# Expert weights staged in bf16 during attention, rows transposed on PE, attention's value products a step later

### What does this kernel compute?

```python
def attn(x, W_Q, W_K, W_V, W_O):            # 16 heads of 64
    Q, K, V = (split_heads(x @ W.T) for W in (W_Q, W_K, W_V))
    attn = jnp.einsum('bhqd,bhkd->bhqk', Q, K) / 8
    probs = jax.nn.softmax(jnp.where(causal, attn, -jnp.inf), axis=-1)
    return merge_heads(jnp.einsum('bhqk,bhkd->bhqd', probs, V)) @ W_O.T

def ffn(x, norm_weight, router_weight, gate_up_weight, down_weight, residual_alpha):
    normed = rmsnorm(x, norm_weight)         # 8 experts, HID = 2816, top 2
    probs = jax.nn.softmax(jnp.einsum('bsd,ed->bse', normed, router_weight), axis=-1)
    topk_w, topk_idx = jax.lax.top_k(probs, 2)
    combine = one_hot_sum(topk_idx, topk_w / topk_w.sum(-1, keepdims=True))
    for e in range(8):
        gate, up = jnp.split(jnp.einsum('bsd,hd->bsh', normed, gate_up_weight[e]), 2, -1)
        moe += combine[..., e, None] * jnp.einsum('bsh,dh->bsd', silu(gate) * up, down_weight[e])
    return x + jnp.clip(residual_alpha, -0.5, 2.0) * moe

x = layernorm(x + attn(x, ...))
x = layernorm(x + ffn(x, ...))
```

### What does the change do?

Four things are changed. In attention the value products of step n - 1 (not n) follow the scores of step n + 1 and the units of step n. GpSimd issues in every second step of attention a DMA from DRAM to DRAM that writes the weights of one chunk as bf16 to `wgub` or `wdnb`, for 12 of the 22 chunks of each of the 8 experts (192 DMAs); the squares of keys and queries are put between them. In the expert tiles these chunks are gathered from the bf16 tables with row indices of their own (`widxs`), the others from f32 as before. And a tile's rows are loaded as they lie, in blocks of 128, and transposed by PE into a PSUM bank, which VectorE copies to `xt`, during the tile before; the ring of gate and up has 18 buffers in place of 20, and the down projection has 3 banks in place of 4.

```diff
-RG = 20
+RG = 18
 RW = 28
 NEV = 3
+TURN_AT = [6, 10, 14, 18]
+STG = [hc for hc in range(HC) if hc % 11 not in (1, 3, 5, 7, 9)]
+NSTG = len(STG)
...
+    wgub = nc.dram_tensor("wgub", [E * NSTG * 128, 2 * D], BF16, kind="Internal").ap()
+    wdnb = nc.dram_tensor("wdnb", [E * NSTG * 128, D], BF16, kind="Internal").ap()
...
+    xrow = [place(f"xrow{i}", [128, D], BF16) for i in range(4)]
...
+    turned = pb[7].bitcast(BF16)
...
+            if n > 0:
+                values(n - 1)
+        values(NQK - 1)
...
+        def turn(r):
+            e.wait_ge(l_row[r % 4], 16 * (r // 4 + 1))
+            if r > 0:
+                e.wait_ge(v_xt, r)
+            for dc in range(8):
+                m = e.transpose(turned[:, dc * 128:(dc + 1) * 128], xrow[r % 4][:, dc * 128:(dc + 1) * 128], idb[:, :])
+            m.then_inc(p_tr, 1)
         e.wait_ge(v_pos, 1)
+        e.wait_ge(l_idb, 16)
+        for r in range(ROWS0[1]):
+            turn(r)
         dn = 0
         for i, (base, n) in enumerate(TILES):
             x = xt[i % 2]
-            e.wait_ge(l_xt[i % 2], 16 * (i // 2 + 1))
+            e.wait_ge(v_xt, ROWS0[i + 1])
...
+                if i + 1 < len(TILES) and hc in TURN_AT[0:TILES[i + 1][1] // 128]:
+                    turn(ROWS0[i + 1] + TURN_AT.index(hc))
...
-                    if dn >= 4:
-                        e.wait_ge(v_ev, dn - 3)
+                    if dn >= 3:
+                        e.wait_ge(v_ev, dn - 2)
                     for hc in range(HC):
                         w = HC * i + hc
                         if tq == 0 and half == 0:
                             e.wait_ge(l_wd[w % RW], 16 * (w // RW + 1))
                             e.wait_ge(v_hid, w + 1)
-                        m = e.matmul(pb[4 + dn % 4][:, :], hid[:, hc * 512 + tq * 128:hc * 512 + (tq + 1) * 128],
+                        m = e.matmul(pb[4 + dn % 3][:, :], hid[:, hc * 512 + tq * 128:hc * 512 + (tq + 1) * 128],
...
+        step(e.scalar_tensor_tensor(widxs.rearrange("p (a b) -> p a b", a=15), tex.unsqueeze(2).to_broadcast([128, 15, NSTG]), float(NSTG * 128),
+                                    cs[:, C_HC:C_HC + NSTG].unsqueeze(1).to_broadcast([128, 15, NSTG]), ALU.mult, ALU.add))
...
+        def turned_out(i, tq):
+            n = TILES[i][1]
+            e.wait_ge(p_tr, ROWS0[i] + tq + 1)
+            if i >= 2:
+                e.wait_ge(p_u, HC * (i - 1))
+            e.tensor_copy(xt[i % 2][:, 0:8 * n].rearrange("p (c t) -> p c t", c=8)[:, :, tq * 128:(tq + 1) * 128],
+                          turned.rearrange("p (c t) -> p c t", c=8)).then_inc(v_xt, 1)
+        for tq in range(4):
+            turned_out(0, tq)
...
+                if i + 1 < len(TILES) and hc in TURN_AT[0:TILES[i + 1][1] // 128]:
+                    turned_out(i + 1, TURN_AT.index(hc))
...
+        def stage(i):
+            ex, k, part = i // (2 * NSTG), i // 2 % NSTG, i % 2
+            r0, r1 = (ex * HC + STG[k]) * 128, (ex * NSTG + k) * 128
+            if part == 0:
+                e.dma_start(out=wgub[r1:r1 + 128, :], in_=wgu[r0:r0 + 128, :]).then_inc(l_stg, 16)
+            else:
+                e.dma_start(out=wdnb[r1:r1 + 128, :], in_=wdn[r0:r0 + 128, :]).then_inc(l_stg, 16)
...
+        for key in ROWS[0:12]:
+            square(key)
+        staged = 0
+        for n in range(NQK):
+            j, i = n // NST, n % NST
+            s, k, _ = STEPS[i]
+            if staged < 2 * E * NSTG and n % 2 == 1:
+                e.wait_ge(p_pv, n)
+                stage(staged)
+                staged += 1
+            for kind, jn, i in units_at(j, s, k):
+                if kind == "K" or kind == "Q":
+                    square(("R", jn, i if kind == "K" else 8 + i))
+                if (kind, i) == ("Q", 3) and jn <= NPAIR - 2:
+                    load_wqk(jn + 1)
+                    if jn % 2 == 0 and jn + 2 <= 6:
+                        e.wait_ge(p_u1, UNO[("V", jn - 2, 15)] + 1)
+                        load_wv(jn // 2 + 1)
...
+        def rows_of(g, table, staged):
+            i, hc = g // HC, g % HC
+            if hc in STG:
+                k = NSTG * i + STG.index(hc)
+                return staged, widxs[:, k:k + 1]
+            return table, widx[:, g:g + 1]
         def load_gu(g):
             if g >= RG:
                 e.wait_ge(p_u, g - RG + 1)
-            e.indirect_dma_start(out=gu[g % RG][:, :], out_offset=None, in_=wgu,
-                                 in_offset=bass.IndirectOffsetOnAxis(ap=widx[:, g:g + 1], axis=0)).then_inc(l_gu[g % RG], 16)
+            table, rows = rows_of(g, wgu, wgub)
+            e.indirect_dma_start(out=gu[g % RG][:, :], out_offset=None, in_=table,
+                                 in_offset=bass.IndirectOffsetOnAxis(ap=rows, axis=0)).then_inc(l_gu[g % RG], 16)
         def load_wd(w):
             if w >= RW:
                 i = (w - RW) // HC
                 e.wait_ge(p_d, 2 * ROWS0[i + 1])
-            e.indirect_dma_start(out=wd[w % RW][:, :], out_offset=None, in_=wdn,
-                                 in_offset=bass.IndirectOffsetOnAxis(ap=widx[:, w:w + 1], axis=0)).then_inc(l_wd[w % RW], 16)
+            table, rows = rows_of(w, wdn, wdnb)
+            e.indirect_dma_start(out=wd[w % RW][:, :], out_offset=None, in_=table,
+                                 in_offset=bass.IndirectOffsetOnAxis(ap=rows, axis=0)).then_inc(l_wd[w % RW], 16)
...
+        e.wait_ge(l_stg, 16 * 2 * E * NSTG)
...
-        def load_xt(i):
+        def load_rows(i):
             base, n = TILES[i]
-            e.dma_start(out=xt[i % 2][:, 0:8 * n].rearrange("p (c t) -> p c t", c=8), in_=xs[base:base + n, :],
-                        transpose=True).then_inc(l_xt[i % 2], 16)
+            for tq in range(n // 128):
+                r = ROWS0[i] + tq
+                if r >= 4:
+                    e.wait_ge(p_tr, r - 3)
+                e.dma_start(out=xrow[r % 4][:, :], in_=xs[base + tq * 128:base + (tq + 1) * 128, :]).then_inc(l_row[r % 4], 16)
         e.wait_ge(l_sc, 16 * 2 * NT)
         e.wait_ge(l_xres, 16 * NT)
-        load_xt(0)
-        load_xt(1)
+        load_rows(0)
+        load_rows(1)
         for i, (base, n) in enumerate(TILES):
             if i + 2 < len(TILES):
-                e.wait_ge(p_u, HC * (i + 1))
-                load_xt(i + 2)
+                load_rows(i + 2)
```

More of the change, by code:

```diff
@@ L105 @@
 NUNIT = len(UNO)
-ROWNO = {u: i for i, u in enumerate(v for v in UNO if v[0] == "R")}
+ROWS = [u for u in UNO if u[0] == "R"]
+ROWNO = {u: i for i, u in enumerate(ROWS)}
 def token_index(half):
@@ L174, in build_nc @@
     widx = place("widx", [128, 15 * HC], I32)
+    idb = place("idb", [128, 128], BF16)
+    widxs = place("widxs", [128, 15 * NSTG], I32)
     zt = place("zt", [128, 256], BF16)
@@ L264, in build_nc @@
     l_sc = sem("l_sc")
-    l_xt = [sem(f"l_xt{i}") for i in range(2)]
+    l_stg = sem("l_stg")
+    l_idb = sem("l_idb")
+    l_row = [sem(f"l_row{i}") for i in range(4)]
     l_gu = [sem(f"l_gu{i}") for i in range(RG)]
@@ L277, in build_nc @@
     p_rank = sem("p_rank")
+    p_tr = sem("p_tr")
     p_g = sem("p_g")
@@ L310, in build_nc @@
     v_pos = sem("v_pos")
+    v_xt = sem("v_xt")
     v_hid = sem("v_hid")
@@ L448, in tensor_program @@
                 unit(4 * j + s, key)
-            values(n)
+            if n > 0:
+                values(n - 1)
+        values(NQK - 1)
         e.wait_ge(a_exp, NQK)
@@ L850, in vector_program @@
                         e.wait_ge(l_ys[r % NEV], 16 * (r // NEV))
-                    e.tensor_copy(ev[r % NEV][:, half * 512:half * 512 + 512], pb[4 + dn % 4][:, :]).then_inc(v_ev, 1)
+                    e.tensor_copy(ev[r % NEV][:, half * 512:half * 512 + 512], pb[4 + dn % 3][:, :]).then_inc(v_ev, 1)
                     dn += 1
@@ L894, in gpsimd_program, with square @@
         e.dma_start(out=trib[:, :], in_=tri[:, :]).then_inc(l_tri, 16)
+        e.dma_start(out=idb[:, :], in_=idn[:, :]).then_inc(l_idb, 16)
         load_wqk(1)
         load_wv(1)
-        r = 0
-        for key in ROWNO:
+        def square(key):
             _, j, i = key
+            r = ROWNO[key]
             src = UNO[("K", j, i)] if i < 8 else UNO[("Q", j, i - 8)]
@@ L904, in gpsimd_program @@
             if r >= 2:
-                e.wait_ge(p_u1, UNO[list(ROWNO)[r - 2]] + 1)
+                e.wait_ge(p_u1, UNO[ROWS[r - 2]] + 1)
             t = kT[j % 2][:, i * 512:(i + 1) * 512] if i < 8 else qT[j % 2][:, (i - 8) * 512:(i - 7) * 512]
             e.tensor_tensor(sq[r % 2][:, :], t, t, ALU.mult).then_inc(g_sq, 1)
[L908 to L915, removed]
+        for key in ROWS[0:12]:
[16 more added lines that the diff above has]
+                        load_wv(jn // 2 + 1)
         e.wait_ge(p_u1, UNO[("K", 7, 7)] + 1)
```

### What does the profiler show before the change?

The page is one execution under the profiler, slowest core; times in us unless marked ns, Lnnn a source line. Parts: engine busy times, 40 slices in busy tenths (PEclk is TensorE's granted clock), DMA queues, the critical chain, the costliest instruction groups (busy, mean ns, idle before and its releaser), DMA issues.

```text
span 3149.6 us, 37820 instructions; the slowest of 8 cores (3115.4 to 3149.6 us)
## 1 busy us (share of the span) xinstructions
PE 2351.7 (75%) x12410; PEld 1126.2 (36%) x12410; DVE 697.1 (22%) x1394; ACT 910.7 (29%) x1198; POOL 798.8 (25%) x848
## 2 busy tenths in 40 slices
PE   7888888888787970749999999999957537636720
PEld 4233233332322450314444444444445325424510
DVE  4323233232223442101121111121111001101123
ACT  0566666666676630100010010010011001001114
POOL 2101011011010004612252252252254235225221
PEclk9999999999998975869999999999978768768865
DMA  9300000000021213999999999999999999999968
GB/s 174 117 7 14 1 8 1 14 7 1 8 48 57 89 56 118 161 164 156 166 179 174 166 180 177 166 180 170 160 176 170 176 162 170 169 165 173 171 195 263
DMA packets 193700, 386.53 MB, mean 123 GB/s; under 512 B 62064, under 2 KB 86000, under 8 KB 192368
## 3 DMA queue, kind: packets, MB, share of 16 engines
q0 software_dynamic: 105664, 301.65, 58.4%
q1 hardware_dynamic: 87856, 82.49, 10.0%
HBM read 587.11 MB, written 61.34 MB: 206 GB/s over the span
## 4 chain that ended last, share of the span: by engine, by line
PE 56%; DMA 18%; issue 7%; ACT 6%; another core or an unknown queue 4%; DVE 4%; SPq 3%; POOL 2%; DVEq 0%; ACTq 0%; POOLq 0%
DMA wd<-wdn,widx 13%; PE sc L481 11%; PE sc L475 11%; PE pa L493 10%; PE pa L433 7%; PE pa L355 6%; ACT pt L544 4%; PE sc L413 4%; PE pa L365 4%; SPq L993 3%; PE pa L400 2%; DMA xr<-xres 2%; DMA ys<-ev 1%; POOL xs L942 1%
## 5 line engine op out<-in xcount | busy, mean ns | idle before, releaser
L493 PE MATMUL pa<-wd,hid 128*128 128x512 bf16 x2024 | 488.9, 399 | 347.8 <-DMA wd<-wdn,widx 347.8
L544 ACT ACTIVATE pt<-sc,bnd 128x1024 bf16<-128x1024 f32 (+1 forms) x576 | 604.1, 1067 | 321.5 <-PE sc L413 313.7
L568 ACT ACTIVATE sil<-sc 128x512 f32<-128x512 f32 (+1 forms) x330 | 164.6, 499 | 1537.9 <-PE sc L475 1519.2
L475 PE MATMUL sc<-xt,gu 128*128 128x512 bf16 (+1 forms) x2640 | 497.5, 332 | 98.4 <-DMA xt<-xs 86.4
L935 POOL DMA_INDIRECT wd<-wdn,widx x330 | 311.5, 944 | 859.0 <-PE pa L493 664.0
L481 PE MATMUL sc<-xt,gu 128*128 128x512 bf16 (+1 forms) x2640 | 495.8, 331 | 6.6 <-DVE hid L844 6.6
L433 PE MATMUL pa<-pt,vv 128*128 128x512 bf16 (+3 forms) x1280 | 355.8, 370 | 170.1 <-DVE pt L701 81.8
L493 PEld LDWEIGHTS pa<-wd,hid 128*128 128x128 bf16 x2024 | 203.5, 101 | 629.3 <-issue 416.4
L928 POOL DMA_INDIRECT gu<-wgu,widx x330 | 311.5, 944 | 236.8 <-PE sc L481 181.4
L475 PEld LDWEIGHTS sc<-xt,gu 128*128 128x128 bf16 x2640 | 258.5, 98 | 285.7 <-issue 108.2
L844 DVE TENSOR_TENSOR hid<-sil,sc 128x512 bf16<-128x512 f32 (+1 forms) x330 | 185.7, 563 | 753.2 <-PE sc L481 749.1
(11 more groups left out here) (149 smaller groups left out, 952.4 us busy)
## 6 DMA issues: line engine op xcount, KB each, us to landing
ys<-ev SPq DMA_DIRECT2D x46, 512.0 KB
xs<-zt SPq DMA_DIRECT2D x1, 11776.0 KB, 45.8
xsb<-xw POOLq DMA_DIRECT2D x8, 1024.0 KB, 37.5
xot<-xo SPq DMA_DIRECT2D x16, 512.0 KB, 3.5
xres<-xh SPq DMA_DIRECT2D x16, 512.0 KB, 2.8
xr<-xres SPq DMA_DIRECT2D x16, 512.0 KB, 9.4
out<-outsb SPq DMA_DIRECT2D x16, 512.0 KB, 6.5
gu<-wgu,widx POOLq DMA_INDIRECT x330, 37.0
```

Source lines behind the costliest of these rows:

```text
L475: m = e.matmul(pb[g % 2][:, 0:n], gu[g % RG][:, dc * 128:(dc + 1) * 128], x[:, dc * n:(dc + 1) * n], start=(dc == 0), stop=(dc == 7))
L493: m = e.matmul(pb[4 + dn % 4][:, :], hid[:, hc * 512 + tq * 128:hc * 512 + (tq + 1) * 128], wd[w % RW][:, half * 512:half * 512 + 512], st ...
L544: e.activation(pt[n % 3].rearrange("p (h q) -> p h q", h=2)[:, :, 0:w], sc[n % 2].rearrange("p (h q) -> p h q", h=2)[:, :, 0:w], AF.Exp, s ...
L568: e.activation(sil[g % 2][:, 0:nn], pb[g % 2][:, 0:nn], AF.Silu).then_inc(a_sil, 1)
```

### How long did it take before?

| | before |
|---|---|
| device time, median of 3 | 3162.3 us (3145.25 to 3305.71) |
| the profiled execution: its own time, its span | 3151.35 us, 3149.6 us |
| spans of the 8 cores | 3115.4 to 3149.6 us |
| busy: PE / ScalarE / VectorE / GpSimd | 75% / 29% / 22% / 25% |
| attention and output projection (130 to 1200 us): PE busy, granted clock, DMA share | 885.38 of 1070 us, 0.91, 0.08 |
| routing and first tile (1200 to 1350 us) | 65.35 of 150 us, 0.70, 0.83 |
| last expert tiles (2500 to 2920 us) | 236.16 of 420 us, 0.76, 1.06 |
| queue of the weights and other software DMAs | 301.65 MB, 58.4% of the span of 16 engines |
| read from and written to HBM | 587.11 MB, 61.34 MB |

### What was predicted before the run?

Weight transfer was taken to bound the stage behind the routing, PE the large tiles after the change. The sum 3,160 - 234 - 20 - 100 = 2,806 us, plus a little for contention, gave 2,820 us, range 2,730 to 2,930 us.

### Did it help?

Run time went down by 7.3%.

| | before | after |
|---|---|---|
| device time, median | 3155.69 us | 2925.77 us (2912.17 to 3051.77, 4 runs) |
| ratio, 95% interval | | 0.9271 (0.9214 to 0.9328) |
| spans of cores 0 to 3 | 3115.4 to 3149.6 us | 2868.6 to 2932.3 us |
| spans of cores 4 to 7 | 3124.5 to 3139.7 us | 2843.3 to 2861.4 us |

The kernel became 230 us faster. Cores 0 to 3 are one die of the chip, cores 4 to 7 the other. In some executions one die falls behind at a lower granted clock, as in the 3051.77 us here, and kernels are compared by the others.

A forecast was written before the change was run, and what follows sets the result against it.

The forecast's parts named there:

- 100, 20, 0 and 234 us: Forecast savings: attention waits 100 us, first transposing load 20 us, staging hidden, expert tiles 234 us (1,406 in place of 1,640).
- Time goes by bytes read, 16/22 of the traffic stays, about 80 us a small tile.: Expert tiles: halving bytes read for 12 of 22 chunks leaves 16/22 of weight traffic, about 80 us a tile, from 109.
- The 3,250 us given for that case: Rival: gathers go by row, experts win nothing, staging costs attention 150 us beyond the later values' gain; over 2% slower: 0.03.
- The large tiles are then PE's, 118 us each.: Large expert tiles: PE bounds them, 115 us of matmuls plus 3 us of transposes each, 8 x 118 = 944 us.
- The rings give a tile's lead, six times 77 us for seven small tiles.: Small expert tiles: DMA bounds them at 77 us; buffered weights give one tile's lead, so 6 x 77 = 462 us.
- Staging meets DMA engines that are busy for 8% and should stay hidden.: Attention: staging, 216 MB read and written, should cost no time because the DMA engines are only 8% busy.
- 100 of the 147 us of waits in attention come back.: Attention: later values remove PE's 75 us mask and 72 us exponential waits; ScalarE's 1,067 ns exponentials limit the gain to 100.
- The first transposing load goes, 20 us.: Before the first expert tile: dropping the transposing load saves 20 us of the 86 us PE waits for its rows.

### Why was the prediction right, and where its sum was off?

The time of 2926 us lay at the upper edge of the forecast range of 2730 to 2930 us, and 106 us above the likeliest value of 2820 us. That it fell inside, by 4 us, is in part luck: the interval of the ratio reaches beyond the edge. The main cause of the measured gain is what was forecast: **12 of 22 chunks are read from DRAM in half the bytes, in a stage that the reads bound.** With the staging (the bf16 copies made during attention) done but every chunk still gathered from f32 the ratio to the kernel before was 0.9821; with those chunks read as bf16 it was 0.9271. That is 5.5%, some 174 us, for the source of 12 chunks alone. A bf16 source also takes the conversion out of the DMA, which no run tested by itself; that the rate of reading stayed the same (point 1) speaks for the bytes.

The four parts, by ratios to the kernel before: value products a step later alone, -2.5%; all the rest without staging and without bf16 gathers, -1.3%; staging switched on with nothing read from its tables, +2.0%; the gathers switched to them, -5.5%. Together -7.3%, the 230 us measured. Each part is uncertain by 0.3 to 0.8 points, worked out from the intervals. The forecast had 100, 20, 0 and 234 us for these four; they came to -79, -40, +62 and -174 us. The gap is thus the staging that was taken for free and the gain by the bytes that was put too high; the other two errors cancel.

1. *"Time goes by bytes read, 16/22 of the traffic stays, about 80 us a small tile."* Right. The small tiles between the first and the last of the seven took 106 to 109 us with no chunk in bf16, 93 to 100 us with six and 79 to 88 us with twelve, with the DMA engines full in each. What the reads delivered was nearly the same: an estimated 350, 345 and 340 GB/s, from 175, 200 and 234 GB/s written. Had gathers gone by row, the tiles would have been equal. (The 3,250 us given for that case does not follow from its terms: 150 us on top of 3,160 us are 3,310 us.)

2. *"The large tiles are then PE's, 118 us each."* Right: nearly all took 116 us, on core 1 with PE busy for 400 of 400 us at the full granted clock, 1.00 (2.4 GHz), transposes included. Of the large tiles the first, right behind the routing, gained most: 139 to 176 us with every chunk from f32, 116 to 138 us with twelve from bf16.

3. *"The rings give a tile's lead, six times 77 us for seven small tiles."* Wrong in size; this is the term behind the 174 us in place of 234. The seven took 537 us on core 7 and 594 us on core 1, where 462 us were forecast (six times the prediction's own 80 us would have been 480). The first small tile already took 76 to 87 us, so no tile's lead was there, and only the last, with no loads behind it, was shorter (56 to 77 us). In the large tiles the DMA engines were busy for only 0.72 to 0.79 of the time. The program lets the loads of down weights wait for a tile's last down product, and GpSimd waited there for 258 us on core 1 during the large tiles: that the rings are too small to store what PE leaves over follows from these waits, but no run with other rings tested it.

4. *"Staging meets DMA engines that are busy for 8% and should stay hidden."* This is the step that failed: it cost 62 us where I had counted none. Between 200 and 800 us the DMA engines were busy for 1.00 of the time and wrote 110 GB/s, so read 220 GB/s by estimate; 330 GB/s together is near what the gathers reached by reads alone. The 216 MB that I had summed up were MiB, 226 MB as the profile counts. At that pace they need some 686 us by estimate, while the 384 steps in which they are issued last only 619 us when a pair takes 116 us, so a backlog had to build up. On core 1 they were issued from 88 to 787 us and the last landed at 846 us. I compared bytes with an idle share and not with a rate.

   The cost does not come from the traffic in itself. The query and key weights of the next pair of heads go through the same queue, behind the staging: they landed a median 42.7 us after their issue (5.2 us before), and PE waited 60.5 us in three places, on core 1. Issued some 80 us earlier, they took 63.7 us to land, PE waited 6.5 us, and pairs 3 to 5 of the heads (counted from 0) fell from up to 142 us to 116 to 119 us, all with the staging running. Without any staging these pairs take just as long.

   The Trainium skill, DMA: Bandwidth & Descriptors, section Two DMAs through the same engine are not ordered, says that within one queue of one DMA engine descriptors start in order. The landing times agree.

5. *"100 of the 147 us of waits in attention come back."* 79 us did, with that edit alone (3063.9 us, ratio 0.9752). On core 1 the value products' waits of 159 us for masks and exponentials became 3 us, but 77 us appeared at the scores, which wait for the exponential that frees their bank. ScalarE's 1.07 us per exponential is the limit in steps without projections, as was said, but it took back 77 us where 47 had been left to it.

6. *"The first transposing load goes, 20 us."* Too low: what is left of the change without the later values, the staging and the bf16 gathers was worth 1.3%, some 40 us, and the new loads of rows are part of it. What they gave by themselves no run shows. On cores 4 to 7 the first gate product starts 53 to 56 us after the positions are known, against 68 to 72 us before. On cores 0 to 3 it started after 82 to 89 us: the third and fourth block of rows landed some 19 us late each, behind the gathers of weights issued at the same moment. It cost little: with the gathers held back until the rows were there, all cores started after 54 to 57 us, but the first tile, 116 us on cores 0 to 3 before that edit, then took 134 to 138 us on seven cores. That kernel was no faster (0.935, 0.9254 to 0.9445).

7. One more difference, which no term of the sum had, lies between the dies. In the full change the four slowest cores, all on one die, needed 556 to 594 us for their small tiles and the other four 537 to 542 us, at the same number of bytes. On the slower die PE stood for 97 to 114 us inside the gate and up products, and the profile names no DMA for it; on the other it never did, and stood for 105 to 111 us before the down products instead, on core 7 for weights. Some of these stops lie in the middle of a product of eight matmuls, where the program waits for nothing, as here on core 1:

```profile
2403.54 0.60 PE L512 MATMUL sc<-xt,gu 128*128 128x256 bf16 x4
2406.23 0.59 PE L512 MATMUL sc<-xt,gu 128*128 128x256 bf16 x2 [2.09 <-issue]
2407.22 0.37 PE L512 MATMUL sc<-xt,gu 128*128 128x256 bf16 x1 [0.41 <-issue]
2408.97 0.37 PE L512 MATMUL sc<-xt,gu 128*128 128x256 bf16 x1 [1.38 <-issue]
```

The kernel before had such stops too, on its cores 4 to 7 (142 to 158 us), but there they took the place of a wait for weights, which was 94 to 119 us on these cores and 271 to 289 us on the others: its seven small tiles took 735 to 739 us on one die and 723 to 732 us on the other. Late rows are not their cause, since with the rows ahead of the gathers one die still took 555 to 595 us. What stops PE there was not tried and stays open.

### What carries over to other kernels?

Work moved into an idle stretch has to be priced by the rate at which it will run, reads and writes together, and not by the idle share it meets; if it fills the stretch, every small load that shares its queue must be issued earlier by the depth of the backlog. Where a stage is bound by reads, count the bytes at their source: copies in bf16 paid here although each expert's weights are read only about twice (15 tiles, 8 experts). And a surplus of a stage that another engine bounds is worth only what the buffers can hold, as far as the waits here show.

### What did the runs show of the hardware?

- DRAM to DRAM copies that cast f32 to bf16 wrote 110 GB/s on a core with its DMA engines at 1.00, where gathers with the same conversion into SBUF wrote 174 to 175 GB/s: read and written bytes together are 330 GB/s there, and the gathers' reads alone 350, both by estimate.
- On the four cores of one die, two row loads of 256 KB on one queue landed some 19 us late each beside gathers on another queue; on the other die they came in time. It was cores 0 to 3 in the profile after and cores 4 to 7 in four of the runs (without staging, with earlier weights, with unused staging and with six chunks).
- In small tiles beside full DMA engines PE stood for 97 to 114 us inside products on the four cores of one die, partly in the middle of a product that waits for nothing, and never on the other die (profile after). In those four runs too it was the die whose rows came late.
- TensorE's granted clock in the small tiles was 0.80 where it was busy for 372 of 550 us (no chunk in bf16) and 0.87 where it was busy for 277 of 350 us (twelve chunks); both averages lie between the levels of 1.2 and 2.4 GHz. In the large tiles, busy throughout, it was 1.00.
